# Stack rows of the first item of two attention runs, built by selection matmuls and PSUM copies in place of SBUF-to-SBUF DMA

### What does this kernel compute?

```python
q = _split_heads(x @ qw + qb)
k = _split_heads(ctx @ kw + kb)
v = _split_heads(ctx @ vw + vb)
scores = jnp.einsum('bqhd,bkhd->bhqk', q, k) / np.sqrt(D // H).astype(np.float32)
if mask is not None:
    scores = scores + mask
probs = jax.nn.softmax(scores, axis=-1)
out = jnp.einsum('bhqk,bkhd->bqhd', probs, v)
...
x = x + _L0_xattn_ref(_layernorm(x, axis=-1), ctx_1024, mask_Bx1x1xS2_ff0, ...)
x = x + _L0_ffn_ref(_layernorm(x, axis=-1), ...)
x = x + _L1_xattn_ref(_layernorm(x, axis=-1), ctx_1024, ctx_1024, ...)
x = x + _L1_ffn_ref(_layernorm(x, axis=-1), ...)
```

### What does the change do?

For keys and queries of item 0 and the queries of item 16 (the keys of item 16 stay with DMA), TensorE multiplies the high and low parts by 0/1 matrices that pick rows: 16 matmuls of 256 columns for one stack, in two halves of PSUM. ScalarE and VectorE each copy one block of 48 partitions of each half into the stack. GpSimd makes the matrices, the first ones at the very start, the second ones between the runs. The mask rows of item 0 move ahead in SyncE's order, and the twelve (item 0) and six (item 16) DMA issues go away. ScalarE's next write of a parts buffer then waits for the selection matmuls instead of the DMAs.

```diff
+        sel2, = overlay([("sel2", [P, 2, 4, P], F32R)])
...
+        sel1 = qst3[:].rearrange("p h s -> p (h s)").rearrange("p (a q r) -> p a q r", a=4, q=4)
...
+        def direct(which, n):
+
+            return n == 0 or (n == NA and which == "q")
+
+        def copied(which, n):
+
+            return sum(96 for i in users(n) if not direct(which, i))
+
+        def selected(which, n):
+
+            return 6 if n else 2 if which == "k" else 4
+
+        def sel_halves(which, n):
+
+            base = selected(which, n) - 2
+            return [(base + h + 1, (S_PS, T_PS)[h], slice(4 * h, 4 * h + 4)) for h in range(2)]
...
-                    yield start_of(n) - 8.5 if n > 1 else -5 - n
+                    yield start_of(n) - 8.5 if n > 1 else -9 if n == 0 else -6
...
+                    if not direct("q", n):
+                        yield from query_rows(n)
...
+                def stack_rows(n, which, at):
+                    part = q_parts if which == "q" else k_parts
+                    sel, a = (sel2, 0) if n else (sel1, 0 if which == "q" else 2)
+                    high, low = sel[:, a], sel[:, a + 1]
+                    yield at
+                    pe.wait_ge(sm["sel_s"], 2 if n else 1)
+                    pe.wait_ge(sm[f"{which}_split"], n + 1)
+                    for h in range(2):
+                        if n:
+                            pe.wait_ge(sm["ehid_lo"], 2 * NE)
+                        elif which == "q":
+                            pe.wait_ge(sm["stack_a"], h + 1)
+                            pe.wait_ge(sm["stack_v"], h + 1)
+                        for p in range(4 * h, 4 * h + 4):
+                            dst, m = (S_PS, T_PS)[h][:, S * (p % 4):S * (p % 4 + 1)], p % 2
+                            pe.matmul(dst, high[:, p // 2, :], part[:, 0, m, :], start=True, stop=False)
+                            last = pe.matmul(dst, low[:, p // 2, :], part[:, 1, m, :], start=False, stop=True)
+                        last.then_inc(sm["stack_ps"], 1)
...
+                        if n == first_of(n) and p < 2:
+                            pe.wait_ge(sm["stack_a"], selected("q", n) - 1 + p)
+                            pe.wait_ge(sm["stack_v"], selected("q", n) - 1 + p)
+                        elif n != first_of(n):
                             pe.wait_ge(sm["s_max"], HG * n + p)
-                        elif p >= 2:
+                        else:
                             pe.wait_ge(sm["s_max"], HG * n + p - 1)
...
-                side_by_side(*(queries(n) for n in ITEMS), *(keys_values(n) for n in ITEMS), *(out_bias(a) for a in range(3)), *(attention(n) for n in ITEMS),
+                side_by_side(stack_rows(0, "k", -10.5), stack_rows(0, "q", -9), stack_rows(NA, "q", T_C0 - 9), *(queries(n) for n in ITEMS), *(keys_values(n) for n in ITEMS), *(out_bias(a) for a in range(3)), *(attention(n) for n in ITEMS),
...
-                        act.wait_ge(sm[f"stk_{which}{SET[n - 1]}"], 96 * used(n - 1))
+                    if n and direct(which, n - 1):
+                        act.wait_ge(sm["stack_ps"], selected(which, n - 1))
+                    elif n:
+                        act.wait_ge(sm[f"stk_{which}{SET[n - 1]}"], copied(which, n - 1))
...
+                def stack_rows(n, which, at):
+                    yield at
+                    dst = (qst if which == "q" else kst)[SET[n]]
+                    if n:
+                        act.wait_ge(sm["kst_one"], 1)
+                    else:
+                        act.wait_ge(sm["init_d"], 2)
+                    for count, pair, slots in sel_halves(which, n):
+                        act.wait_ge(sm["stack_ps"], count)
+                        act.activation(flat(dst[0:3 * DH, slots, :]), pair[0:3 * DH, :], ACT.Copy).then_inc(sm["stack_a"], 1)
...
-                    gp.memset(zeros[:], 0.0).then_inc(sm["zeros_s"], 1)
+                    gp.memset(zeros[:], 0.0).then_inc(sm["ident_s"], 1)
+                    selection(sel1, (0, 1), (2,), (0, 2), (1,))
+                    yield -14.5
                     gp.memset(qst[0][:].bitcast(F32), 1.0).then_inc(sm["init_d"], 1)
...
+                def selection(dst, *blocks):
+
+                    ch(gp.memset(dst.bitcast(F32), 0.0))
+                    for a, cs in enumerate(blocks):
+                        for c in cs:
+                            view = dst[:, a].rearrange("p q (s c d) -> p q s c d", s=2, c=4)[:, :, :, c, :]
+                            last = gp.affine_select(out=view, in_=view.bitcast(F32), compare_op=ALU.not_equal, fill=1.0, base=0,
+                                                    pattern=[[-1, 4], [-64, 2], [-4, DH]], channel_multiplier=1)
+                    last.then_inc(sm["sel_s"], 1)
+
+                def second_selection():
+                    yield T_E0 + 18
+                    gp.wait_ge(sm["oT_ps"], 2 * NA)
+                    selection(sel2[:], (0, 1), (2,))
...
+                def stack_rows(n, which, at):
+                    yield at
+                    dst = (qst if which == "q" else kst)[SET[n]]
+                    if n:
+                        dve.wait_ge(sm["kst_one"], 1)
+                    else:
+                        dve.wait_ge(sm["init_d"], 2)
+                    for count, pair, slots in sel_halves(which, n):
+                        dve.wait_ge(sm["stack_ps"], count)
+                        dve.tensor_copy(flat(dst[64:64 + 3 * DH, slots, :]), pair[64:64 + 3 * DH, :]).then_inc(sm["stack_v"], 1)
```

More of the change, by code:

```diff
@@ L46 @@
     ctx_ld ctx_hi_s x_ld2 x_ld3 mask_ld0 mask_ld1 mask_ld2 mask_ld3 stk_k0 stk_k1 stk_k2 stk_k3 stk_q0 stk_q1 stk_q2 stk_q3 stk_m0 stk_m1 stk_m2 stk_m3
-    ident_s zeros_s init_d init_p vext_s cols_s mask_s w0_hi w0_lo xbe_s consts_s
+    ident_s sel_s stack_ps stack_a stack_v init_d init_p vext_s cols_s mask_s w0_hi w0_lo xbe_s consts_s
     xn_var xn_ready h_ready ctx_ready hT_ps hT_hi_s hT_ready q_ps q_hi_s q_split k_ps k_hi_s k_split v_ps v_ready
@@ L389, in setup @@
                     sp.dma_start(b1c[:], b1).then_inc(sm["small_ld"], 16)
-                    sp.wait_ge(sm["zeros_s"], 1)
+                    sp.wait_ge(sm["ident_s"], 3)
                     for i in range(NE * CAP // P):
@@ L462, in stack_q, with query_rows @@
                     j, t0 = SET[n], start_of(n)
+                    if not direct("q", n):
+                        yield from query_rows(n)
+                    yield t0 + (8.1 if lead(n) else 8.9)
+                    sp.wait_ge(sm["m_row"], n + 1)
+                    r = max_row(n)
+                    sp.dma_start(qst[j][r:r + 65:64, :, :].bitcast(F32), m_hi[:].bitcast(F32)).then_inc(sm[f"stk_m{j}"], 16)
+                def query_rows(n):
+                    t0 = start_of(n)
                     yield t0 - (8.3 if n and n - (last_user(n) or -9) > 3 else 6.8)
@@ L468, in stack_q @@
                         sp.wait_ge(sm["kst_one"], n - NA + 1)
-                    elif n:
+                    else:
                         sp.wait_ge(sm["init_p"], 2 * n)
-                    else:
-                        sp.wait_ge(sm["init_d"], 2)
                     stack(n, "q", (0,))
@@ L475, in stack_q @@
                     stack(n, "q", (1,))
[L476 to L479, removed]
                 def expert_weights(e):
@@ L515, in _ @@
                 side_by_side(setup(), weights(), *(context(n) for n in ITEMS if layer(n) != SELF),
-                             *(stack_mask(n) for n in range(B + 4)), *(stack_k(n) for n in ITEMS), *(stack_q(n) for n in ITEMS),
+                             *(stack_mask(n) for n in range(B + 4)), *(stack_k(n) for n in ITEMS if n), *(stack_q(n) for n in ITEMS),
                              *(expert_weights(e) for e in range(NE)), *(expert_tokens(e) for e in range(NE)), *(expert_store(e) for e in range(NE)),
@@ L599, in attention @@
                         if p == 0:
-                            pe.wait_ge(sm[f"stk_k{j}"], 96 * used(n))
-                            pe.wait_ge(sm[f"stk_q{j}"], 96 * used(n))
+                            if not direct("k", n):
+                                pe.wait_ge(sm[f"stk_k{j}"], copied("k", n))
+                            if not direct("q", n):
+                                pe.wait_ge(sm[f"stk_q{j}"], copied("q", n))
                             if n < B + 4:
                                 pe.wait_ge(sm[f"mask_ld{j}"], 32 * used(n))
-                        if n == NA and p == 0:
-                            pe.wait_ge(sm["ehid_lo"], 2 * NE)
-                        elif n != first_of(n) or p == HG:
+                        if n == first_of(n) and p < 2:
+                            pe.wait_ge(sm["stack_a"], selected("q", n) - 1 + p)
+                            pe.wait_ge(sm["stack_v"], selected("q", n) - 1 + p)
+                        elif n != first_of(n):
                             pe.wait_ge(sm["s_max"], HG * n + p)
-                        elif p >= 2:
+                        else:
```

(20 more changed lines are left out.)

### Where does the old version spend its time?

How to read it: one execution, slowest core, us unless ns; L and a number is a source line. 1 busy time by engine, 2 the same in 40 slices (tenths; PEclk the granted TensorE clock), 3 DMA queues, 4 the chain that set the end, 5 groups by cost and what they waited for, 6 DMA issues and landing times.

```text
span 901.1 us, 17468 instructions
## 1 busy us (share of the span) xinstructions
PE 757.3 (84%) x6830; PEld 625.3 (69%) x6830; DVE 617.9 (69%) x1206; ACT 448.2 (50%) x717; POOL 398.4 (44%) x381
## 2 busy tenths in 40 slices
PE   4668999999999887999883599962577999879897
PEld 4545777777777655999882599962455777558896
DVE  4567887888878762699987267634768998755332
ACT  2135776677767666655422144410135766664222
POOL 7565563443445545635457320008836553332200
PEclk9789999999999999999995699995669999999999
DMA  8966777758776602000030576443866766400011
GB/s 194 177 124 97 127 124 101 102 95 133 110 120 106 83 3 94 25 1 21 28 116 12 183 230 211 150 84 80 140 107 106 107 84 90 55 2 13 16 33 35
DMA packets 58501, 83.78 MB, mean 93 GB/s; under 512 B 8722, under 2 KB 35345, under 8 KB 58372
## 3 DMA queue, kind: packets, MB, share of 16 engines
q1 hardware_dynamic: 55170, 76.47, 44.5%
q0 software_dynamic: 3072, 6.04, 3.0%
q10 hardware_dynamic: 178, 0.16, 0.1%
HBM read 36.74 MB, written 10.11 MB: 52 GB/s over the span
## 4 chain that ended last, share of the span: by engine, by line
PE 65%; DVE 16%; DMA 6%; issue 4%; ACT 3%; POOL 3%; SPq 2%; ACTq 0%; POOLq 0%; DVEq 0%
PE ps L186 11%; PE ps L187 9%; PE ps L188 9%; PE ps L613 8%; PE ps L677 7%; DVE nmax L1312 6%; PE ps L635 4%; PE ps L210 3%; PE ps L830 3%; PE ps L840 3%; PE ps L651 2%; SPq L429 2%; DMA kst<-k_parts 2%; ACT prob L923 1%; DMA qst<-m_hi 1%
## 5 line engine op out<-in xcount | busy, mean ns | idle before, releaser
L1312 DVE TENSOR_REDUCE nmax<-ps 128x4 f32<-128x1024 f32 x192 | 234.8, 1224 | 90.9 <-PE ps L613 89.1
L923 ACT ACTIVATE prob<-ps 128x1024 f32<-128x1024 f32 x192 | 196.3, 1022 | 75.4 <-PE ps L635 73.6
L1096 POOL TENSOR_TENSOR rstd<-var,half 128x2 f32<-128x2 f32 x56 | 43.9, 784 | 277.7 <-DVE var L1263 200.9
L613 PE MATMUL ps<-kst,qst 50*128 50x256 f32 (+1 forms) x768 | 99.8, 341 | 35.8 <-DVE nmax L1312 24.4
L613 PEld LDWEIGHTS ps<-kst,qst 50*128 50x128 f32 (+1 forms) x768 | 60.3, 195 | 76.5 <-DVE nmax L1312 44.7
L677 PE MATMUL ps<-prob,vext 128*32 128x256 f32 x1536 | 104.8, 391 | 0.6 <-ACT oext L936 0.6
L635 PE MATMUL ps<-qst,kst 51*128 51x256 f32 (+1 forms) x768 | 81.9, 292 | 16.6 <-ACT prob L923 9.7
L635 PEld LDWEIGHTS ps<-qst,kst 51*128 51x128 f32 (+1 forms) x768 | 60.9, 192 | 23.1 <-ACT prob L923 13.0
L677 PEld LDWEIGHTS ps<-prob,vext 128*32 128x32 f32 x1536 | 40.7, 110 | 31.4 <-issue 2.5
L1104 POOL TENSOR_SCALAR hres<-xres,mv,rstd 128x256 f32<-128x256 f32 x48 | 58.8, 1232 | 2.5
L936 ACT ACTIVATE oext<-ps 128x256 f32<-128x256 f32 x96 | 36.9, 384 | 43.9 <-PE ps L651 24.7
(11 more groups left out here) (238 smaller groups left out, 2239.5 us busy)
## 6 DMA issues: line engine op xcount, KB each, us to landing
kst<-k_parts SPq DMA_DIRECT2D x144, 128.0 KB, 5.6
qst<-q_parts SPq DMA_DIRECT2D x144, 128.0 KB, 4.1
e_raw<-in_ein SPq DMA_DIRECT2D x7, 1024.0 KB, 5.2
e_raw<-in_eout SPq DMA_DIRECT2D x7, 1024.0 KB, 6.0
ctx_raw<-in_ctxT SPq DMA_DIRECT2D x16, 256.0 KB, 6.1
out<-xres SPq DMA_DIRECT2D x8, 256.0 KB, 2.1
moe_in<-zeros SPq DMA_DIRECT2D x14, 128.0 KB
moe_out<-vext SPq DMA_DIRECT2D x7, 256.0 KB, 5.6
```

The lines of the kernel that those rows point to most:

```text
L613: last = pe.matmul(score_pair(n, p)[:, 512 * s + S * t:512 * s + S * (t + 1)], qst[j][a:b, p, t * P:(t + 1) * P], kst[j][a:b, p, :], start ...
L923: act.activation(probs[p % 4][:].rearrange("p i t s -> p (i t s)"), T_PS, ACT.Exp).then_inc(sm["exp_done"], 1)
L1096: last = gp.tensor_tensor(rstd[i][:], var[i][:], half[:], ALU.pow)
L1312: dve.tensor_reduce(nmax[n % 2][:, :, :, p].rearrange("p t s -> p s t"), score_pair(n, p).rearrange("p (s t k) -> p s t k", s=2, t=TB), AX ...
```

### What were the times without the change?

| | before |
|---|---|
| median of 3 | 903.81 us |
| the profiled execution's own time | 902.82 us |
| its span | 901.1 us |
| PE busy | 757.3 us (84%) |
| DVE busy | 617.9 us (69%) |
| ACT busy | 448.2 us (50%) |
| chain that ended last | PE 65%, DVE 16%, DMA 6%, issue 4%, ACT 3% |
| DMA kst<-k_parts on that chain | 2% of the span |
| one 128x1024 PSUM read by ScalarE (prob, L923) | 1022 ns |
| one 256-column matmul of a projection on the chain, 37 us / 560 us into the span | 0.21 / 0.12 us |
| granted TensorE clock, 20:30 / 30:40 us | 0.95 / 0.53 |

### What did the forecast say?

The prediction took the kernel to wait for transfers where the change acts, with TensorE's program order limiting the gain. It summed 903.8 - 2.5 (start) - 3 (second run) = 898.3 us and predicted 898 us, range 889 to 904.

### What happened to the run time?

The edit saved 0.58% of the run time.

The changed kernel takes 899.87 us, the median of 20 runs (894.66 to 905.36), against 904.63 us for the kernel before (20 runs, 902.18 to 909.65): a ratio of 0.9942 with a 95% interval of 0.992 to 0.9964, or about 5 us less. A ratio given here is estimated from the fast runs of both kernels and is not exactly the quotient of the two medians; of all the runs told here it leaves out one, the slow one of 912.28 us. The profiled execution took 894.66 us, with a span of 892.9 us. It is one of the quickest of its kernel, so the 8.2 us between the two profiled spans (901.1 - 892.9) overstate the gain by some 3 us.

What follows compares the result with a forecast made beforehand.

Steps and rivals of the forecast that it cites:

- the first term: At the start of the kernel, item 0: first score between 29 and 33 us, likeliest 29.5, or 2.5 us gained.
- the second: At the second run, queries of item 16: the first score comes 1 to 4 us sooner, say 3 us.
- its own list of steps: At the start: key stack 16 to 19 us, query stack 22, transposes and values 25, item 1's queries 28, split 29.5, keys 31.
- bonus: In places not named: a steadier TensorE may also hold the higher clock; no size was given.
- The way to slower: TensorE stays at the lower clock, added work delays the start's first score to 33.5 us, second run gives nothing: 905.5 us.

### Why the total was right and one of its two terms was not

**The cause of the gain is the start of the kernel.** With selection for item 0 alone the kernel took 898.12 us against 903.8 us, a ratio of 0.9913 (0.9879 to 0.9947). With selection for item 16's queries alone it took 903.63 us, a ratio of 1.0004 (0.9976 to 1.0032). The whole change measured 0.9942 (0.992 to 0.9964). All four kernels with selection at the start that were timed over several runs lie at 0.9906 to 0.9951 with intervals below 1; the three without it lie at 0.9987 to 1.0004 with intervals that hold 1. The prediction summed 2.5 us at the start and 3 us at the second run to 898 us, inside its range of 889 to 904 us; 899.87 us was measured. That the sum held was luck: the first term was too small (2.5 us, where 3.7 us are gained by item 4) and the second should have been nothing, and the two errors cancelled.

**The start: right mechanism, too small a size.** The prediction said that the waits for copies and mask rows would go, and that TensorE's program order would keep most of that gain from the first score, since the transposes and projections of item 1 stand ahead of it. It put the first score at 29.5 us, though its own list of steps ended with the keys of item 1 at 31 us. The score came at 28.86 us in the profiled execution and at 28.9 to 31.1 us in the five kernels that were profiled with selection for item 0; the four with its copies by DMA had 30.3 to 32.5 us. So the mean gain at the first score is 1.6 us. At the first maximum of item 4 (VectorE's first `nmax` of that item) it is 3.7 us on average (108.1 against 111.8 us) and still 3.7 us at item 12. The prediction stopped its count at the first score and missed what came behind it. Part of that is one more wait for a transfer: from item 2 to item 3 the two traces with copies and a high clock there took 18.5 and 18.6 us, with a wait of 0.5 us for the copy of item 2's maximum rows, and the four with selection took 17.8 us without it.

**What releases the time at the start.** Two things waited for the copies: the mask rows issued behind them, and ScalarE's next write of the parts buffer. Moving the mask rows ahead of the query copies, all copies left to DMA, gave 904.14 us, ratio 0.9987 (0.9954 to 1.002): then the last query copy took 7.05 us to land and ScalarE idled 5.18 us for the buffer. With selection and the mask rows back in their old place, the first score still came at 30.44 us and waited for no transfer. So the sooner first score comes from the removed copies, not from the order of the mask rows.

**The clock, which the prediction named as a bonus.** TensorE was granted the lower of its two levels (1.2 and 2.4 GHz) for 25 to 43 us of the first 110 us with selection and for 39 to 58 us with copies by DMA, and within each kind more of it mostly went with a later item 4. The mean clock of the timed runs points the same way: 0.925 to 0.930 in the four kernels with selection at the start that were timed over several runs, 0.916 to 0.922 in the kernel before beside them. The run that was to part the two causes does not: 52 added matmuls that removed no wait gave a ratio of 0.9991 (0.9969 to 1.0013) and left item 4 at 112.07 us, but they left the time at the lower clock at 39.3 us as well, as in the kernel before. So added matmuls bought neither; what more of the higher clock would give by itself, no run shows. An estimate from the nine traces: with one slope for the time at the lower clock and one step between the two kinds, a fit of item 4's time gives 0.21 us for each us at the lower clock and a step of 1.6 us. By it some 2 of the 3.7 us go with the clock, but single traces lie up to 1.8 us off the fit, so the split stays open. The Trainium skill (TensorE: Matmul & The Clock Gate, Part 1: The HAM clock gate) says that the moment of the first rise differs from run to run of one kernel; the traces agree: the rise came at 11.2, 11.5, 16.8, 18.2 and 19.1 us in the five kernels with selection for item 0, whose matmuls up to 16 us are the same.

**Behind item 12.** From item 12 to the keys of item 17 all nine kernels do the same matmuls, and the time goes with the clock: 339.5 us in the trace of the whole change with 41.0 us at the lower level, 341.1 to 341.4 us in five with 44.4 us, 341.8 us in one with 47.8 us, 343.7 us in two with 51.2 us. The means are 340.9 us with selection at the start and 342.6 us without. With the 3.7 us up to item 12 this comes near the 5 us that was measured, but whether the sooner start decides that clock or chance does, no run shows.

**The second run: the step that failed.** The prediction expected the first score to come 3 us sooner there, since it let the stack and the transposes push the end of item 17's projection only from 636.5 us to 636 to 639 us. In the changed kernel the projection ended 10.3 us after the low part of item 16's queries, which would be 639.2 us on that clock. The prediction counted TensorE's queue and left out VectorE's and ScalarE's, and it did not ask what SyncE would do with its free time. Both took the gain back:

- The low part of item 17's transposed input stands behind the two stack copies (2.37 us), a bias row and four additions. It started 6.7 us after the low part of item 16's queries, where it was 3.9 us. Of these 2.8 us, 1.2 us came ahead of it, since the high part started that much later behind the selection matmuls and ScalarE's two stack copies, and 1.6 us were VectorE's queue. From those queries to the first score it was 10.3 us, where it had been 10.9 us; in the three traces with the site as it was made it was 10.3 to 10.6 us, and 10.2 to 10.9 us in the four with copies by DMA. With that low part moved ahead of the additions the score came 2.4 us sooner against the keys of item 17 and the kernel took 898.23 us against 907.05 us beside it, ratio 0.9906 (0.9872 to 0.994), an interval that overlaps that of the whole change.
- SyncE used to sit waiting for item 16's queries; now it issues the 256 KB context load of item 18 at once, at 600.1 us, among the gathers. That costs 1.0 us: item 16's normed input starts 19.1 to 19.2 us after item 17's keys with the load there, and 18.1 to 18.2 us without it, in nine traces.

Together the second site is slightly a loss: item 20's first maximum comes 121.4 to 121.8 us after the keys of item 17 in the three traces with the change there as it was made, and 120.3 to 121.0 us in the four with copies by DMA. The times don't show this loss: with the second site alone the ratio was 1.0004.

**The way to slower.** The prediction's worst case was a TensorE at the lower clock that delays the first score to 33.5 us. In the trace with the latest rise among those with selection (19.1 us) all sixteen key matmuls ran at 0.21 us each, and the first score still came at 31.06 us. The clock was high there from 19.1 to 29.4 us, so a start that stays at the lower level throughout was not seen.

### What carries over to other kernels?

Before a transfer is replaced by work on engines, list for each engine that gets new work what stands right behind it in its program; the wait that is removed is only worth what the next queue leaves of it (TensorE's idle time of 2.7 to 4.0 us ahead of the second run's first score went, and 2.8 us came back, 1.6 us of it in VectorE's queue). Ask also what the engine that is set free will start sooner, and beside what: a load that used to come late enough may now share the DMA engines with the gathers that set the pace. And take a site's worth from a kernel that has that site alone, some items later and not at the first instruction that is released.

### What did the runs show of the hardware?

- VectorE's addition of two SBUF operands (`xres<-gat,wsel,xres`) takes 0.48 us, and took 2.15 us when GpSimd's `xres<-xres,rows` (1.27 us) ran into it; four of them took 3.46 and 3.34 us in two kernels, against 1.79 us. The Trainium skill (SBUF — State Buffer, Who interferes with whom) says that a VectorE instruction with two SBUF inputs contends with a GpSimd instruction that reads SBUF; both traces agree, since each group of additions ends within 0.3 us of the end of GpSimd's addition. A change that shifts one engine by 1 us can meet such an overlap or lose it.
- The lower clock also comes back in stretches of a few microseconds in the middle of the stages, at other places in each execution: at 312 us in the kernel before, after 7 us in which TensorE was busy for 4.37 us, and at 343 us after, behind 7 us with 4.72 us busy. From item 12 to the keys of item 17, with the same matmuls, nine traces took 339.5 to 343.7 us with 41.0 to 51.2 us at the lower clock, some 0.4 us for each us of it. So a pair of profiles is not enough for a change of 5 us.
- The copy of a 48x1024 block from PSUM takes 1.2 us on VectorE and 1.0 us on ScalarE, as long as the 128x1024 reads of PSUM in the page of the profile (1224 ns for VectorE's maximum, 1022 ns for ScalarE's exponential): no saving from the fewer partitions is seen.
